# Unused transposes on TensorE in the wait before an FFN's first slot rows

### Which function is being tuned?

```python
# layer 1: adj is 2048 x 2048
normalized_adj = d_inv_sqrt[:, None] * adj * d_inv_sqrt[None, :]
x = x + relu((normalized_adj @ layernorm(x)) @ W + b)
# layer 2: E = 8 experts, D = 256, H = 1024, TOP_K = 2
flat_x = layernorm(x)
raw_weights = softmax(flat_x @ gate_w + gate_b, axis=-1)
top_w, top_idx = top_k(raw_weights, 2)
gate_output = (one_hot(top_idx) * top_w[..., None]).sum(axis=-2)
h = gelu(einsum('td,edh->teh', flat_x, w1) + b1)
expert_out = einsum('teh,ehd->ted', h, w2) + b2
x = x + einsum('ted,te->td', expert_out, gate_output)
```

### What was edited?

After the last rank product and the wait for its reading, TensorE runs 72 f16 transposes of the identity matrix into a part of PSUM bank 7; nothing reads the result. The read of the expert words stands directly behind them, ahead of the wait for `ptab_ready` and of the first `turn_rows`; before, it stood behind the first tile's up product.

```diff
+WARM = 72
...
+            for _ in range(WARM):
+                pe.transpose(PS[:, 7, 0:D].bitcast(F16)[:, 0:P], identh[:, :], identh[:, :])
+            words = load_experts()
             pe.wait_ge(ptab_ready, 1)
             turn_rows(0, 0)
             turn_rows(0, 1)
             for h in range(HT):
                 up(PREP[0], 0, 0, h)
-            words = load_experts()
             turn_rows(0, 2)
             for h in range(HT // 2):
                 up(expert(0, 1), 0, 1, h)
```

### What did one profiled run look like?

The page is one execution under the profiler, slowest core; times in us unless marked ns, Lnnn a source line. Parts: engine busy times, 40 slices in busy tenths (PEclk is TensorE's granted clock), DMA queues, the critical chain, the costliest instruction groups (busy, mean ns, idle before and its releaser), DMA issues.

```text
span 433.6 us, 11307 instructions
## 1 busy us (share of the span) xinstructions
PE 381.0 (88%) x3469; PEld 316.5 (73%) x3469; DVE 302.5 (70%) x1002; ACT 250.1 (58%) x530; POOL 136.3 (31%) x127
## 2 busy tenths in 40 slices
PE   0787999997999898915999999999999999999970
PEld 0565888876878787815788888888888888888740
DVE  3788761487888888896687676666667666676650
ACT  2233333385766776774666666666666666666620
POOL 3233210034456345360143322222222222222221
PEclk9958999999999999965999999999999999999995
DMA  8999994116657576625133332333333333332221
GB/s 305 423 417 422 315 342 194 39 60 199 232 182 258 176 265 211 228 79 161 52 50 52 46 57 46 56 48 49 48 52 52 53 51 52 52 52 23 24 32 13
DMA packets 26071, 59.24 MB, mean 137 GB/s; under 512 B 3616, under 2 KB 20128, under 8 KB 21792
## 3 DMA queue, kind: packets, MB, share of 16 engines
q1 hardware_dynamic: 18144, 48.63, 33.0%
q0 software_dynamic: 7152, 9.46, 13.5%
q10 hardware_dynamic: 720, 0.44, 0.3%
HBM read 44.53 MB, written 13.99 MB: 135 GB/s over the span
## 4 chain that ended last, share of the span: by engine, by line
PE 73%; DVE 8%; DMA 8%; POOL 3%; issue 3%; ACT 2%; SPq 1%; ACTq 0%; POOLq 0%
PE PS L983 19%; PE PS L1120 15%; PE PS L1107 8%; PE PS L1109 8%; PE PS L1108 8%; PE PS L1121 8%; DMA stage<-w_in 3%; DMA arena<-adjT_in 3%; PE PS L1087 2%; PE PS L960 2%; POOL rstd L356 2%; DVE arena L769 2%; POOL xs L381 1%; ACT scratch L445 1%; PE PS L951 1%
## 5 line engine op out<-in xcount | busy, mean ns | idle before, releaser
L513 ACT ACTIVATE stage<-PS,b,inv 128x128 f32<-128x128 f32 x312 | 126.0, 454 | 70.9 <-PE PS L1109 70.9
L983 PE MATMUL PS<-Y,arena 128*128 128x256 f32 x512 | 123.8, 390 | 0.0
L1107 PE MATMUL PS<-Y,arena 128*128 128x128 f16 x624 | 122.4, 221 | 0.0
L1109 PE MATMUL PS<-Y,arena 128*128 128x128 f16 x624 | 122.4, 221 | 0.0
L1108 PE MATMUL PS<-Y,arena 128*128 128x128 f16 x624 | 122.4, 221 | 0.0
L1120 PE MATMUL PS<-arena,stage 128*128 (+1 forms) x312 | 117.9, 380 | 0.0
L393 POOL DMA_INDIRECT y_out<-Y,idu x39 | 64.3, 1648 | 166.4 <-DVE Y L918 153.4
L983 PEld LDWEIGHTS PS<-Y,arena 128*128 128x128 f32 x512 | 94.6, 192 | 11.0
L1107 PEld LDWEIGHTS PS<-Y,arena 128*128 (+1 forms) x624 | 61.9, 99 | 35.7 <-issue 0.3
L1121 PE MATMUL PS<-arena,stage 128*128 (+1 forms) x312 | 85.0, 273 | 0.0
L889 DVE TENSOR_SCALAR stage<-stage,sc 128x512 f16<-128x512 f32 x78 | 37.9, 486 | 46.6 <-ACT stage L513 45.9
(11 more groups left out here) (114 smaller groups left out, 441.8 us busy)
## 6 DMA issues: line engine op xcount, KB each, us to landing
arena<-adjT_in SPq DMA_DIRECT2D x16, 1024.0 KB, 24.4
stage<-w_in SPq DMA_DIRECT2D x16, 1024.0 KB, 5.9
Y<-xs SPq DMA_DIRECT2D x39, 132.5 KB, 2.1
xs<-pad SPq DMA_DIRECT2D x17, 132.5 KB, 10.8
stage<-x_in SPq DMA_DIRECT2D x4, 512.0 KB, 12.3
x<-x_in SPq DMA_DIRECT2D x16, 128.0 KB, 2.5
y_out<-x SPq DMA_DIRECT2D x16, 128.0 KB
b2r<-b_in SPq DMA_DIRECT2D x1, 1024.0 KB, 5.6
```

Source lines behind the costliest of these rows:

```text
L513: act.activation(g[:, j % 2, h * P:(h + 1) * P], psum_h(h), ACT.Gelu, bias=b1[:, bass.ds(e, 1), h:h + 1].rearrange("p a b -> p (a b)"), sc ...
L983: last = pe.matmul(r, arena[:, c:c + P], Y[:, k, :], start=(k == 0 and not (i < EARLY and i % 2)), stop=(k == T - 1), skip_group_check=True)
L1107: pe.matmul(o, hi, x_hi, start=(k == 0), stop=False)
L1109: last = pe.matmul(o, w1_at(e, 1, c), x_hi, start=False, stop=(k == KD - 1))
```

### What were the times without the change?

| | before |
|---|---|
| time, median of 3 runs | 435.87 us (435.84 to 438.51) |
| time of the profiled execution | 435.6 us |
| span of the profiled execution | 433.6 us |
| TensorE matmul busy | 381.0 us (88% of the span) |
| VectorE busy | 302.5 us (70%) |
| ScalarE busy | 250.1 us (58%) |
| GpSimd busy | 136.3 us (31%) |
| TensorE's share of the chain that ended last | 73% |
| mean granted TensorE clock | 0.953 of full speed |

### What was expected?

TensorE was taken to bound the FFN: 2.5 us saved by the first up product and the 1.28 us gap gone bring the first down product 2.8 to 4.2 us earlier, carried to the end: 432.4 us, range 430.9 to 435.4.

### Faster or slower?

Faster: a run takes 0.53% less time than it did.

The changed kernel took 436.28 us (median of 20 runs, 432.49 to 438.69). The kernel before, run beside it, took 437.88 us (median of 20, 435.84 to 443.08). The ratio is 0.9947, 95% interval 0.9925 to 0.9969: 2.3 us faster, with 1.4 to 3.3 us inside the interval; the medians alone lie 1.6 us apart. The 435.87 us known ahead of the prediction came from three runs, and lay near the lowest of the twenty.

What follows compares the result with a forecast made beforehand.

Steps and rivals of the forecast that it cites:

- The transposes raise the clock: Ahead of the first up product: 72 transposes fill TensorE's wait, so that product runs at full clock, 2.5 us saved.
- a clock that the transposes leave low: Rival at the first up product: transposes do not raise the clock; mostly about 435 us, at worst 437.3; chance 0.25.
- The gap of 1.28 us goes: Behind the first up product: TensorE's idle during the read of the expert words, 1.28 us, disappears.
- the price of the word read: Behind the transposes, ahead of the first rows: the read costs 1.28 us, words read by 197 to 200.3 us.
- my 2.8 to 4.2 us: First down product moves from 208.2 us to 204.0 to 205.4 us, a gain carried to the end.

### Why was the prediction right in its mechanism and wrong in its number?

I forecast 432.4 us (range 430.9 to 435.4), 3.5 us below the 435.87 us known then; the changed kernel took 436.28 us beside 437.88 us before, and the ratio of 0.9947 stands for 2.3 us. The main cause of the measured gain is that TensorE's stretch from the last routing product to the first down product of the FFN became 3.0 us shorter, 14.11 and 14.12 us in two traces of the changed kernel against 17.13 us in one trace of before: the unused transposes had the clock at full for the first up product, and the idle of 1.28 us behind it went, which together gave 3.83 us, while the moved read let the up products start 0.81 us later. TensorE bounds what follows (it waits for nothing there in these traces), so most of the gain is carried to the end, as I forecast. Not all of it: from the first down product to the end it was 225.6 us before, 225.9 and 226.1 us in the changed kernel, and 225.7 to 226.2 us in its variants. So 2.5 to 2.7 of the 3.0 us reached the end in these traces, inside the 1.4 to 3.3 us of the times; whether the 0.3 to 0.5 us is scatter was not followed up.

- **The transposes raise the clock: right.** In all five traces with the 72 transposes the clock rose from half (1.2 GHz) to full (2.4 GHz) among them, 3.5 to 4.7 us after the first, and the up products ran at 0.056 us each; in the three traces without them it was still at half when the first slot rows were transposed, and up products ran at 0.107 us each until it rose. I had given a clock that the transposes leave low a chance of 0.25. The Trainium skill, "TensorE: Matmul & The Clock Gate", Part 4, states that transposes do not engage the full clock. The traces here show that they do: while nothing else ran on TensorE, the granted clock went from 0.50 to 1.00. With zeros read in place of the words at the start of TensorE's program, so that no read was in the way, the kernel took 13.11 us for the stretch with the transposes and 14.93 without; 0.35 us of that is a later arrival of the rows, which leaves some 1.5 us for the clock.
- **The gap of 1.28 us goes: right.** Row transposes followed the first up product without idle. Full clock and the lost gap together took 3.83 us off the time from the first up matmul to the third tile's row transposes; I had 2.5 + 1.28 = 3.78 us. That the two agree so well owes something to the one trace of before, from which both come: in it the clock stayed at half for almost the whole first up product, until 6.6 us after the first row transposes, where it rose after 3.1 and 4.1 us in the traces of two other kernels without the unused transposes.
- **Neither part alone gives the whole.** With the transposes alone the kernel took 0.9996 of the time before (0.9959 to 1.0034), and the stretch 17.01 and 15.38 us in two traces. A faster up product covers less of the read behind it, whose visible idle grew to 2.0 and 2.1 us, and in one of two traces the clock fell to half again at its end, which cost 1.4 us. With the moved read alone the stretch took 15.23 us and the kernel 0.9987 of the time before (0.9946 to 1.0027). Of the 1.9 us that this saved, 1.7 came with a clock that rose sooner than in the trace of before; the lost gap and the later start of the up products nearly cancel (1.28 and 1.11 us). With both parts it took 14.1 us. By time alone the read's part and both parts are not told apart, as their intervals overlap.
- **The step that failed in the gain: the price of the word read.** I put the read behind the transposes at 1.28 us, the idle that the trace of before shows for it, and gave it no wait of its own. It is 3.2 us, of which the sequencer had hidden the rest under matmuls that were still running, and it cannot begin before VectorE has written the words. In the trace after, it ran from 198.1 to 201.4 us, while the first rows had landed at 200.05 us. Laid over the trace of before, its end is at 199.6 us: inside the wide 197 to 200.3 us that I gave, but 0.95 us later than 1.28 us behind the transposes' end would put it. With zeros read at the start of the program in place of the words, the stretch was 1.0 us shorter (13.11 us). This put the gain near the low end of my 2.8 to 4.2 us: 3.0 us, where the predicted time stood for 3.5.
- **The step that failed in the level: the time that I subtracted from.** 432.4 us was 3.5 us taken off 435.87 us. The kernel before came to 437.88 us over twenty runs, 2.0 us more than the three runs I started from; that is half of the 3.9 us between 432.4 and the measured 436.28, and the other half is the gain, 1.6 us between the medians in place of 3.5. The measured ratio, 0.9947, applied to 435.87 us gives 433.6 us, inside the range of 430.9 to 435.4 us. The forecast ratio, 432.4 / 435.87 = 0.992, lies just outside the interval of 0.9925 to 0.9969. The spread comes from ahead of the change: in eight traces the last routing product started between 189.6 and 195.6 us. In the five that reach it at 192.7 us or later the mean granted clock between 100 and 150 us is 0.93 to 0.97; in the other three it is 1.00. The two go together here; that one causes the other was not tested.

### What carries over to other kernels?

Unused work in a wait paid here when the clock was up as the real work arrived and no register read stood behind the first product; with the read left there, the time did not change (0.9996). So look for the next gap before counting the gain. Only 72 transposes were tried. The idle that a register read shows is only the part not hidden under work already issued: take its length from the sequencer's own lines (3.2 us here, where 1.28 us were seen), and ask what its end will hold up in the new place. When single executions differ by more than the change, lay the traces over each other at the last instruction that the change can't touch.

### What was not expected of the hardware?

- With f16 transposes by the identity as TensorE's only work, its granted clock rose from 0.50 to 1.00 in five traces of five, 3.5 to 4.7 us after they began.
- With the transposes alone, an idle of 2.13 us behind the up products was followed by a fall of the clock to half in one execution (17.01 us for the stretch), and one of 2.00 us by none in another (15.38 us). Idles of 2.23 and 2.11 us ahead of the first rows, in the two traces of the changed kernel, were followed by none.
- With no unused transposes, the clock rose 3.1, 4.1 and 6.6 us after the first row transposes in three traces (with the read moved alone, with zeros read early, and before), so one trace of a kernel that starts this work at half clock does not fix what the half clock costs.
- One load of eight words into TensorE's registers took 0.77 to 0.84 us, but the eight pairs of register instructions behind it some 2.4 us more.
